# A GNN and mixture-of-experts kernel: expert weights loaded as pairs of units, 1 MB per transfer

**Profiler page.** One profiled execution on the slowest core, in us unless ns is written; L12 is line 12 of the kernel. 1 busy time (PEld: TensorE's weight loads), 2 busy tenths in 40 slices (PEclk: granted clock), 3 DMA queues, 4 the chain that ended last, 5 costly groups with the idle time before them and its releaser, 6 DMA issues.

```text
span 1161.0 us, 17165 instructions
## 1 busy us (share of the span) xinstructions
PE 949.3 (82%) x5609; PEld 808.5 (70%) x5610; DVE 709.8 (61%) x1326; ACT 460.4 (40%) x785; POOL 325.3 (28%) x157
## 2 busy tenths in 40 slices
PE   3969879999659999957949434599999999999980
PEld 3747778887448677636839321599899999989970
DVE  7882686665855366495583683175366495554482
ACT  2311575542323334113121121265456575555660
POOL 4133100000001244130110035254335364444454
PEclk9979899999778999887969865599879999999995
DMA  7121100000941121121110005567458577656554
GB/s 241 53 73 57 53 0 1 1 1 1 335 175 37 37 73 37 37 73 55 37 55 1 0 1 156 198 210 251 164 168 276 188 257 249 204 197 217 195 181 133
DMA packets 45946, 135.68 MB, mean 117 GB/s; under 512 B 7209, under 2 KB 7590, under 8 KB 45646
## 3 DMA queue, kind: packets, MB, share of 16 engines
q1 hardware_dynamic: 38258, 125.04, 31.6%
q0 software_dynamic: 4480, 5.14, 1.7%
q10 hardware_dynamic: 3164, 4.91, 1.2%
HBM read 113.39 MB, written 21.67 MB: 116 GB/s over the span
## 4 chain that ended last, share of the span: by engine, by line
PE 65%; DVE 16%; issue 9%; POOL 4%; DMA 3%; ACT 2%; DVEq 1%; POOLq 0%; SPq 0%; ACTq 0%
PE bank L666 53%; PE bank L757 7%; DVE BIG L961 2%; POOL wsp L389 2%; POOL BIG L389 2%; DVE stats L968 2%; PE bank L684 1%; DVE Z L1013 1%; DMA U<-in_wmoe 1%; DVE HB L1116 1%; POOL BIG L422 1%; PE bank L890 1%; DVE Z L1017 1%; DMA BIG<-og_rows,slot 1%; DVE X L1340 1%
## 5 line engine op out<-in xcount | busy, mean ns | idle before, releaser
L666 PE MATMUL bank<-BIG 128*128 128x512 f32 (+6 forms) x1503 | 267.2, 336 | 0.0
L666 PEld LDWEIGHTS bank<-BIG 128*128 128x128 f32 (+3 forms) x1503 | 228.6, 193 | 32.6 <-issue 7.3
L385 POOL TENSOR_TENSOR wsp<-raw,wsp 128x1024 fp32r<-128x1024 f32 x36 | 90.7, 2537 | 478.8 <-ACT wsp L437 478.8
L666 PE MATMUL bank<-wsp,BIG 128*125 128x512 f32 (+1 forms) x612 | 157.1, 407 | 3.4 <-DVE BIG L961 3.4
L389 POOL TENSOR_TENSOR wsp<-raw,wsp 128x1024 fp32r<-128x1024 f32 x40 | 96.4, 2414 | 219.8 <-ACT wsp L437 131.4
L666 PEld LDWEIGHTS bank<-BIG,wsp 128*128 128x128 f32 x1080 | 142.7, 208 | 10.3 <-issue 8.3
L666 PE MATMUL bank<-BIG,wsp 128*128 128x256 f32 (+1 forms) x1080 | 142.9, 296 | 7.5 <-issue 7.5
L437 ACT ACTIVATE wsp<-raw 128x1024 fp32r<-128x1024 f32 x112 | 115.1, 1054 | 75.1 <-PE bank L666 74.6
L666 PEld LDWEIGHTS bank<-wsp,BIG 128*125 128x125 f32 (+1 forms) x612 | 113.1, 191 | 36.4 <-issue 11.9
L666 PE MATMUL bank<-wsp,XT 128*125 128x512 f32 x480 | 120.3, 414 | 4.8 <-issue 3.0
L666 PEld LDWEIGHTS bank<-wsp,XT 128*125 128x125 f32 x480 | 94.6, 198 | 30.2 <-issue 4.3
(11 more groups left out here) (204 smaller groups left out, 1030.2 us busy)
## 6 DMA issues: line engine op xcount, KB each, us to landing
raw<-in_wmoe SPq DMA_DIRECT2D x76, 512.0 KB, 4.4
HB<-in_wmoe SPq DMA_DIRECT2D x38, 512.0 KB, 4.4
U<-in_wmoe SPq DMA_DIRECT2D x38, 512.0 KB, 4.4
raw<-in_wstat SPq DMA_DIRECT2D x36, 512.0 KB, 3.4
xg_rows<-BIG SPq DMA_DIRECT2D x1, 6656.0 KB, 23.5
og_rows<-BIG SPq DMA_DIRECT2D x1, 6144.0 KB, 39.4
Z<-xg_rows SPq DMA_DIRECT2D x10, 512.0 KB, 4.3
og_rows<-Z ACTq DMA_DIRECT2D x9, 512.0 KB, 5.3
```

The costliest lines, as they stand in the source:

```text
L385: pool.tensor_tensor(low, raw[:, slot, :], hi.bitcast(F32), ALU.subtract).then_inc(weight_lo, 1)
L666: last = pe.matmul(o_, l, r, start=start and n == 0 and m == 0, stop=stop and n == len(terms) - 1 and m == 2)
```

**Old kernel.**

| | before |
|---|---|
| median of three runs | 1160.54 us |
| profiled execution | 1162.81 us, its span 1161.0 us |
| TensorE busy over the span | 949.3 us (82%), mean granted clock 0.884 |
| VectorE, ScalarE, GpSimd busy | 709.8, 460.4, 325.3 us |
| chain that ended last, by engine | TensorE 65%, VectorE 16%, issue 9%, GpSimd 4%, DMA 3% |
| expert weight loads | 152 of 512 KB |
| TensorE from 860 to 1100 us | 40 us busy in each 40 us, granted clock 1.00 |
| TensorE from 820 to 860 us | 37.29 us busy, granted clock 0.66 |

**Computes.**

```python
# L1_ffn: 8 experts, each row goes to its 2 best; D = 512, Dh = 2048
for e in range(E):
    h = gelu(z @ W1[e] + b1[e])          # W1[e]: 512 x 2048
    y = h @ W2[e] + b2[e]                # W2[e]: 2048 x 512
    out = out + gate[:, e:e+1] * y       # only rows that chose e
```

**Patch.** Two neighbouring units are loaded by one transfer of 1 MB. One semaphore now stands for a pair of raw places, the load of a pair waits until both of its places have been given back, and the hi copy of either unit waits for the whole pair. The copies, the subtractions and the matmuls stay as they are, one unit at a time.

```diff
-        item_raw = [sem(f"item_raw_landed{i}") for i in range(DEEP)]
+        item_raw = [sem(f"item_raw_landed{i}") for i in range(DEEP // 2)]
...
-            for k in range(RING):
-                sp.wait_ge(weight_lo, STATIC - RING + k + 1)
-                sp.dma_start(raw_slot(k), wmoe[0, k]).then_inc(item_raw[k], 16)
+            def raw_pair(k):
+                n = k % DEEP
+                if n < RING:
+                    return raw[:, n:n + 2, :]
+                return (HB if n < RING + 2 else U)[:, 0:4, :].rearrange("p (k a) n -> p k (a n)", k=2)
+
+            for k in range(0, RING, 2):
+                sp.wait_ge(weight_lo, STATIC - RING + k + 2)
+                sp.dma_start(raw_pair(k), wmoe[0, k:k + 2].rearrange("k p n -> p k n")).then_inc(item_raw[k // 2], 16)
...
-            for k in range(RING, DEEP):
+            for k in range(RING, DEEP, 2):
                 if k == RING + 2:
                     sp.wait_ge(acc_full, ACC["FB"] + NT)
-                sp.dma_start(raw_slot(k), wmoe[0, k]).then_inc(item_raw[k], 16)
+                sp.dma_start(raw_pair(k), wmoe[0, k:k + 2].rearrange("k p n -> p k n")).then_inc(item_raw[k // 2], 16)
...
-                for m in range(PER_ITEM):
+                for m in range(0, PER_ITEM, 2):
                     k = m + DEEP
-                    sp.wait_ge((even_lo, odd_lo)[m % 2], i * 8 + (m // 2 + 1))
-                    sp.dma_start(raw_slot(k),
-                                 wmoe[bass.ds(here if k < PER_ITEM else after, 1), k % PER_ITEM]
-                                 .rearrange("a p n -> (a p) n")).then_inc(item_raw[k % DEEP], 16)
+                    sp.wait_ge(even_lo, i * 8 + (m // 2 + 1))
+                    sp.wait_ge(odd_lo, i * 8 + (m // 2 + 1))
+                    sp.dma_start(raw_pair(k),
+                                 wmoe[bass.ds(here if k < PER_ITEM else after, 1),
+                                      k % PER_ITEM:k % PER_ITEM + 2]
+                                 .rearrange("a k p n -> (a p) k n")).then_inc(item_raw[k % DEEP // 2], 16)
...
-                act.wait_ge(item_raw[k % DEEP], i * 32 + 16 * (k // DEEP + 1))
+                act.wait_ge(item_raw[k % DEEP // 2], i * 32 + 16 * (k // DEEP + 1))
```

**Predicted.** The prediction took TensorE's rows of matmuls to bound the expert loop. Later pair loads would still land in time and the halved SyncE issues lay off the chain, summing to about zero: 1160 us, no change, range 1150 to 1168 us.

**After the run.** Change in run time: -1.3%.

| | before | changed |
|---|---|---|
| executions timed together | 4 | 4 |
| median | 1160.07 us | 1145.36 us |
| lowest to highest | 1156.93 to 1161.5 us | 1140.95 to 1147.92 us |
| profiled execution, its span | 1162.81, 1161.0 us | 1140.95, 1139.1 us |
| mean granted clock of the profiled span | 0.884 | 0.897 |

The ratio is 0.9873 (95% interval 0.9836 to 0.991): the changed kernel is 14.7 us, 1.3%, faster. The profiled execution of it is the fastest of its four, and that of the kernel before is slower than all of its four, so their spans differ by 21.9 us, some 7 us more than the medians.

The account below looks back on a forecast made before the run.

Parts of the forecast that it names:

- TensorE bounds the loop: Expert loop, from about 831 us to the tail: the chain of waits is rows of matmuls with only short transposes between.
- no weight transfer stands in its chain: Expert loop: no transfer of weights stands in TensorE's chain, so the change pays only if it shortens something else.
- 8.8 us: Landing of a pair, taken as twice one unit's 4.4 us; 1.4 + 8.8 = 10.2 us, still under 11.4 us.
- the sum on the path is therefore about zero: Expert loop: later pair loads still land in time, and the halved SyncE issues are awaited by nothing on the chain.
- The by-product: First turn from wide to narrow code: shifted loads may shrink TensorE's 2.71 us idle until the clock holds; about 1145 us.
- The branch: The faster outcome, by over 0.5%, chance 0.18: idle time at the turn shrinks, the clock holds, about 1145 us.
- The cost feared: Another stop at a change of code, stretched by larger transfers: clock falls again, 16 us, about 1176 us; slower chance 0.16.

**Why the prediction was wrong.**

The main cause of the gain of 14.7 us is the moment at which one weight load per item starts. Waiting for both places of a pair puts the load into HB some 1.7 us later against the matmuls (5.60 us after the last row of 36 matmuls begins, before 3.94 us), and thereby behind two fetches of code at the first turn from the wide item's code back to the narrow one's. TensorE's stop there falls from 2.70 to 1.24 us, the clock stays up, and the 222 matmuls behind it take 28.62 in place of 41.38 us. The size of the transfers isn't needed for that: the kernel before with one added wait, on that load alone, took 1147.46 us, and the changed kernel with only HB loaded singly took 1160.97 us.

- That TensorE bounds the loop and that no weight transfer stands in its chain was right. A pair lands in 4.9 us; the prediction allowed 8.8 us and rightly found it harmless.
- The step that failed is "the sum on the path is therefore about zero". The prediction had seen that a load would start about 1.1 us later (the one that mattered: 1.7 us) and asked only whether weights then come too late for their user. It didn't ask what else uses the DMA engines while they move, though the page lists a queue for instructions. What it put at nothing was worth 14.2 us in the profiled executions, 1.46 us of stop and 12.76 us of matmuls at the low clock.
- How the load's start does it: by the packets' starts the second fetch came 3.2 to 4.2 us after the first in the three profiled kernels with the early load (before; HB loaded singly; first fills as pairs), and 1.3 to 1.4 us after it in the five with a later one. In the first three TensorE resumed 4.06 to 4.13 us after the second fetch began, each time; in the five it resumed 4.41 to 4.66 us after it, so something else ends the short stop. The third fetch isn't it: it began between 1.15 us before and 0.17 us after TensorE resumed, with the stop at 1.1 to 1.3 us throughout. That the fetches are TensorE's own is inferred from these times and from the later turns of the same kind, which have neither a fetch nor a stop; the trace names no engine for them. That the packets of the load are what holds the second fetch back is argued from the times as well; shown is that the load's start decides.
- The Trainium skill, "Runtime: NRT & Kernel Launch", section "Instruction fetch mechanics", says that a sequencer fetches code in blocks of 16 KiB by a DMA queue of its own, and that a taken branch to code outside its window stalls until the fetch is done. The trace agrees so far: packets of 0.02 MB on a queue of their own, and a stop beside them at the first turn from wide to narrow. At the later turns of that kind it shows neither.
- The by-product was named, with its mechanism and nearly its size: "the idle time and the low clock after it cost some 16 us ... about 1145 us". The two profiled executions show 1.46 + 12.76 = 14.2 us of it given back, and 1.24 us of the stop remain. That its 1145 us meets the median of 1145.36 us so closely is in part luck, since the start of the loop gave another 2.4 us between the two. The branch was right in kind, but it got a chance of 0.18, for which the prediction gives no working. The timeline could have raised it: the load at 823.73 us lay ahead of the stop at 828.25 us, and the pair's wait could only move it later. Whether later helps hangs on the times of the fetches, which the prediction left out.
- The cost feared, a stop stretched by larger transfers, shows once and small: from the first item's row load to its matmuls 11.45 us in place of 10.26 us (11.55 us in the second profiled execution of the changed kernel). Larger first fills gave more than that back: the stretch from the scatter to that row load took 20.93 to 22.38 us with pairs and 23.94 to 25.96 us without, and with pairs there alone the kernel took 1156.55 us in place of 1159.77 us.

**What to carry to other kernels.**

When a change only moves transfers in time, look for what else goes through the DMA engines then: code fetches at the first pass of a branch or loop are on the list, and an idle time of TensorE that ends with "issue" beside one is a hint. Price a stop of TensorE with the low clock behind it, not by its own length: here the low clock behind stops of 1.3 to 2.7 us cost 8 to 13 us. If a gain comes from such a moment, seek the single wait that makes it; here one added wait did what the whole change did in the loop.

**What the runs showed of the hardware.**

- The granted clock, once fallen, stayed low for long: with TensorE busy all of 840 to 850 us it was still 0.50 in the kernel before, and 0.64 with the one added wait. The 222 matmuls then took 36.71 to 41.38 us in four profiled executions, against 28.62 us.
- Behind a stop of 1.34 us the clock fell in one profiled execution, behind stops of 1.1 to 1.27 us it held in four. Behind stops of 2.61 to 2.71 us it fell in all three. These counts set no limit: with the pair's wait on single loads, whose profiled stop was 1.1 us, three of ten executions ran at the lower mean clock.
- A code fetch of 16 KB began 3.2 to 4.2 us after the one ahead of it where a weight load was issued between them (three profiled kernels), and 1.3 to 1.4 us after it where none was (five). On this point the Trainium skill, "DMA: Bandwidth & Descriptors", section "Queues, rings and completion order", says that a DMA engine goes round its queues packet by packet; that lets a fetch wait behind a packet of weights, but no run here shows the order within an engine.
